# Transformer layer on eight cores: all token sums of a seven-product FFN on VectorE, and one row of means loaded earlier

## The chip, the cores and the metric

The kernel runs on the 8 cores of one Trainium2 chip, each on its own 2048 of the 16384 tokens, with no exchange between them. The metric is the device time of the slowest core in microseconds. A core has TensorE (PE, matmuls), VectorE (DVE), ScalarE (ACT), GpSimd (POOL) and SyncE (SP), which here only issues DMAs.

## What is computed

```python
xn = _layernorm(x)                                   # x: 2 x 8192 x 2048, fp32
x + attn(xn, wq, wk, wv, wo) + ffn(xn, weight)
# attn: q, k, v projections, rope, softmax over the 16 heads of one token, output projection
# ffn:
w_scale = max(mean(abs(weight)), 1e-6)
w_quant = clip(round(weight / w_scale), -1, 1)
a_scale = max(abs(x), axis=-1)
x_quant = clip(round(x * (127 / a_scale)), -127, 127)
y = (x_quant @ w_quant.T) * (w_scale * a_scale / 127)
```

## The kernel before

A core's 2048 tokens are worked in two halves, h = 0 and 1, of 1024. A stage is one matrix product of one half: SQ, SK, SV (projections, each 16 blocks of outputs x 2 blocks of 512 tokens, 16 matmuls a group), SO (output projection, 32 groups) and SF (the FFN). TensorE goes through `STAGES` in order; the last four are SO of half 0, SF of half 0, SO of half 1, SF of half 1. Attention of a half is woven into an earlier stage. Each engine has a program of its own, written in the same order of groups; nothing schedules at run time, and an engine meets the others only at waits on semaphores. A wait stops everything behind it on its engine, SP's queue of DMAs included.

**Quantised tokens.** In an SO stage, for each of 32 tiles (128 features x 512 tokens), GpSimd's `centre_residual` adds the negated mean, a row of 1024 tokens spread over all partitions in the buffer `BA` (`load_row(BA, NEGMEAN, h, d_BA)`), to a residual tile that SP has loaded (`xr_load`). VectorE's `quantise_tile` multiplies by the row in `BB`, rounds and clips into bf16 (`XQ`, the tile R in rows of the trace), and `o_out` adds the projection's bank to the residual. TensorE may start group n only when group n - 4 has left its bank, which is VectorE's `v_ev`.

**Seven products.** The FFN of a half is a 2 x 2 block product done in seven products instead of eight, for 8 batches b of outputs: x11, x12, x21, x22 are the four blocks of the quantised tokens (feature half, token half), and the products m take x11 (m = 2), x22 (5), x4 = x21 - x11 (4), x3 = x12 - x22 (3), x1 = x11 + x22 (1), x6 = x12 + x1 (6), x7 = x21 + x1 (7). A product is 8 matmuls of 128x512. `SEQ` gives their order: the first 21 products (slots 0 to 20) serve b = 0 to 2, namely m = 2 in slots 0 to 2, m = 5 in 3 to 5, m = 4 in 6 to 8, m = 3 in 9 to 11, then (b, m) = (0,1), (1,1), (0,6), (1,6), (0,7), (1,7), (2,1), (2,6), (2,7); after that each batch has its own seven, 2, 5, 1, 4, 3, 7, 6. 56 products in all. In batch 0 each product waits, eighth by eighth (`c`), for the sum that it reads.

**Who sums, before.** VectorE does x4 (after the last tile is quantised, line 872), x1 (line 877, slots 3 to 6) and x6 (line 881, slots 8 to 11), as instructions of 1024 elements, `k` = 0 to 3. GpSimd does x3 (line 1198, eight at slot 0) and x7 (line 1205, slots 6 to 12), as instructions of 512, `c` = 0 to 7.

**Outputs.** For m = 2, ScalarE's `keep_m2` copies the bank to `fbuf[b % 3]` (the third of these is the front half of `BA`); for m = 5 and 1 VectorE adds or subtracts there (lines 894, 898). m = 4 and 3 are scaled into a buffer `tb` (line 912), m = 7 and 6 are added to fbuf and scaled (917, 919). GpSimd's `add_y` (line 1217) adds `tb` to the output tile, and VectorE's output y waits for `add_y` of y - 2. Then SP stores the tile (`out_store`).

**SP in the FFN.** For each slot q, in this order: for even q, the load of unit q/2 + 4 (two products' factors, `f_load`, 512 KB, once unit q/2 - 1 has been used); the store of slot q's output; after b >= 3's last product, residual tiles for the next half; and, behind (b, m) = (6, 6) of half 0, the row of negated means of half 1 into `BA`.

Of the kernel before, what the change touches and what calls it, by code (L numbers as in the profile page):

```python
# [11 lines left out]
ALU = mybir.AluOpType  # L12
# [48 lines left out]
def earlier(h, b):  # L61

    if b >= 3:
        return h * 8 + b - 3
    return None if h == 0 else (6, 7, 5)[b]

# [84 lines left out]
PEAK0_AT = {6 + 2 * k: k for k in range(8)}  # L153
MOM_AT = {10 + (5 * k) // 2: 8 + k for k in range(8)}
PEAK1_AT = {12 + (5 * k) // 2: 8 + k for k in range(8)}


def build_nc():
# [23 lines left out]
    def sem(name):  # L182
        return st.enter_context(nc.semaphore(name))
# [94 lines left out]
    v_t = sem("v_t")  # L278
    g_q = sem("g_q")
    v_x4 = sem("v_x4")  # L280
    g_x3 = sem("g_x3")
    g_x7 = sem("g_x7")
    v_mx = sem("v_mx")
    v_rs = sem("v_rs")
    v_tr = sem("v_tr")
# [82 lines left out]
    def sync_prog(e):  # L368
# [132 lines left out]
        for h in range(2):  # L501
            for s in range(NBATCH):
                if h == 0 or s >= 12:
                    xr_load(h, s)
                if s >= 24 and s % 2 == 0:
                    f_load(h, (s - 24) // 2)
            f_load(h, 4)
            if h == 0:
                e.wait_ge(v_xq, NBATCH)
                load_row(BB, QFACTOR, 1, d_BB)  # L510
            for q, (b, m) in enumerate(SEQ):
                if q % 2 == 0 and q >= 2 and q // 2 + NW - 1 < NPROD // 2:
                    f_load(h, q // 2 + NW - 1)
                if m in Y_AT:
                    out_store(h, Y_AT[m](b))
                if h == 0 and b >= 3 and m == 6:

                    for s in range(XR_AT[b], XR_AT[b + 1]):
                        xr_load(1, s)
                if h == 0 and (b, m) == (6, 6):  # L520

                    e.wait_ge(v_y[2], 6)
                    e.wait_ge(v_y[3], 6)
                    load_row(BA, NEGMEAN, 1, d_BA)
            if h == 0:
                for k in range(4):
                    e.wait_ge(v_y[k], 8)
                load_row(S, YSCALE, 1, d_S)
# [3 lines left out]
    def tensor_prog(e):  # L532
# [40 lines left out]
        def product(h, q):  # L573

            b, m = SEQ[q]
            u = unit(h, SF, q)
            i = h * 8 + b
            bank = M1_BANKS[b % 2] if m == 1 else BANKS[b % 3][m in (5, 3, 6)]
            e.wait_ge(d_f[u % NW], 16 * LOADS[u])
            p = earlier(h, b)  # L580
            if m == 2 and p is not None:
                e.wait_ge(v_y[2], p + 1)
            if m == 5 and p is not None:
                e.wait_ge(v_y[3], p + 1)
            if m == 1 and i >= 2:
                e.wait_ge(v_f, i - 1)

            if m in (2, 5) and b == 0:
                e.wait_ge(a_exp, 2 * NBATCH)
            elif m in (2, 5) and b == 1:  # L590
                e.wait_ge(v_tr, 2 * NBATCH)
                e.wait_ge(a_av, 2 * NBATCH)
            elif m in (2, 5) and b == 2:
                e.wait_ge(v_ev, EVICTED[last(h, SO) - (3 if m == 2 else 2)])
            elif m == 1 and b < 2:
                e.wait_ge(v_ev, EVICTED[last(h, SO) - 1 + b])
            if m == 4:
                e.wait_ge(a_c2, i + 1)
            elif m == 3:
                e.wait_ge(v_e, i + 1)  # L600
            elif m == 7:
                e.wait_ge(v_y[0], i + 1)
            elif m == 6:
                e.wait_ge(v_y[1], i + 1)
            for c in range(8):
                if b == 0:

                    key, of, each, more = {
                        2: (v_xq, NBATCH, 2, 1), 5: (v_xq, NBATCH, 2, 18), 4: (v_x4, 8, 1, 1),
                        3: (g_x3, 8, 1, 1), 1: (v_x1, 8, 1, 1), 6: (v_x6, 8, 1, 1),  # L610
                        7: (g_x7, 8, 1, 1)}[m]
                    e.wait_ge(key, h * of + each * c + more)
                mov = {1: lambda: xsum(h, X1, c), 2: lambda: xblock(h, 0, 0, c),
                       3: lambda: xblock(h, 0, 1, c), 4: lambda: xblock(h, 1, 0, c),
                       5: lambda: xblock(h, 1, 1, c), 6: lambda: xsum(h, X6, c),
                       7: lambda: xsum(h, X7, c)}[m]()
                at = (q % 2) * 1024 + c * 128
                r = e.matmul(bank, W[u % NW][:, at:at + 128], mov,  # L618
                             start=(c == 0 and m in (1, 2, 5)), stop=(c == 7),
                             skip_group_check=True)  # L620
            r.then_inc(p_mm, 1)
# [92 lines left out]
    def vector_prog(e):  # L714
# [146 lines left out]

        def sum_tokens(h, which, k):

            c = slice(2 * k, 2 * k + 2)
            xq = XQ[h][:].rearrange("p (i c n) -> p i c n", i=2, n=HALF)
            xs = XS[h][:, 0:12288].rearrange("p (k c n) -> p k c n", k=3, n=512)
            x11, x12 = xq[:, 0, c, 0:512], xq[:, 0, c, 512:1024]
            x21, x22 = xq[:, 1, c, 0:512], xq[:, 1, c, 512:1024]
            if which == 4:
                if k == 0:  # L870
                    e.wait_ge(v_xq, (h + 1) * NBATCH)
                e.tensor_tensor(x21, x21, x11, ALU.subtract).then_inc(v_x4, 2)
            elif which == 1:
                if k == 0:
                    e.wait_ge(v_xq, (h + 1) * NBATCH)
                    e.wait_ge(p_mm, last(0, SO) + 1 if h == 0 else last(0, SF) + 1)
                e.tensor_tensor(xs[:, X1, c, :], x11, x22, ALU.add).then_inc(v_x1, 2)
            else:
                e.wait_ge(g_x3, 8 * h + 2 * k + 2)
                e.wait_ge(v_x1, 8 * h + 2 * k + 2)  # L880
                e.tensor_tensor(xs[:, X6, c, :], x12, xs[:, X1, c, :], ALU.add
                                ).then_inc(v_x6, 2)

        def ffn_out(h, q):
            b, m = SEQ[q]
            i = h * 8 + b
            A, B = BANKS[b % 3]
            fb = fbuf[b % 3]
            if m == 2:
                return  # L890
            e.wait_ge(p_mm, INDEX[h, SF, q, 0] + 1)
# [55 lines left out]
        for n, (h, stg_, ob, t) in enumerate(GROUPS):  # L947
# [30 lines left out]
            if stg_ in (SQ, SK, SV):  # L978
                if not ON_ACT[n] and n not in (1, 3):
                    evict(n)  # L980
                if stg_ == SV and ob == NOB - 1:
                    row_scale(h, t)
            elif stg_ == SO:
                s = 2 * ob + t
                if s >= 1:
                    o_out(h, s - 1)
                if s == NBATCH - 1:
                    quantise_tile(h, s)
                    o_out(h, s)
            else:  # L990
                if ob == 0:
                    for k in range(4):
                        sum_tokens(h, 4, k)
                ffn_out(h, ob)
                if 3 <= ob < 7:
                    sum_tokens(h, 1, ob - 3)
                if 8 <= ob < 12:
                    sum_tokens(h, 6, ob - 8)

    def scalar_prog(e):  # L1000
        def deviation(a):
# [69 lines left out]
        def keep_m2(h, q):  # L1071
            b, m = SEQ[q]
            i = h * 8 + b
            e.wait_ge(p_mm, INDEX[h, SF, q, 0] + 1)
            if b < 2:

                e.wait_ge(p_av, 2 * NBATCH)
            elif b == 2:
                e.wait_ge(g_d, (h + 1) * NBATCH)
            p = earlier(h, b)  # L1080
            if p is not None:
                e.wait_ge(v_y[2], p + 1)
                e.wait_ge(v_y[3], p + 1)
            e.activation(fbuf[b % 3], BANKS[b % 3][0], AF.Copy).then_inc(a_c2, 1)  # L1084

        def mixed(h, b):
            n = h * NBATCH + b
# [47 lines left out]
    def gpsimd_prog(e):  # L1135
# [56 lines left out]
                e.wait_ge(d_q[1], 16 * (2 * b + 1))  # L1192
                e.tensor_tensor(q22, q12, csum, ALU.add).then_inc(g_q, 1)

        def sum_tokens_3(h, c):

            e.wait_ge(v_xq, h * NBATCH + 2 * c + 18)
            e.tensor_tensor(xblock(h, 0, 1, c), xblock(h, 0, 1, c), xblock(h, 1, 1, c),
                            ALU.subtract).then_inc(g_x3, 1)

        def sum_tokens_7(h, c):

            e.wait_ge(v_x4, 8 * h + c + 1)
            e.wait_ge(v_x1, 8 * h + c + 1)
            e.tensor_tensor(xsum(h, X7, c), xblock(h, 1, 0, c), xsum(h, X1, c), ALU.add  # L1205
                            ).then_inc(g_x7, 1)

        def add_y(h, q):
            b, m = SEQ[q]
            s = Y_AT[m](b)  # L1210
# [13 lines left out]
        for n, (h, stg_, ob, t) in enumerate(GROUPS):  # L1224
# [11 lines left out]
                s = 2 * ob + t  # L1236
                centre_residual(h, s)
            if stg_ == SF:
                if ob == 0:
                    for c in range(8):  # L1240
                        sum_tokens_3(h, c)
                if SEQ[ob][1] in Y_AT:
                    add_y(h, ob)
                if 6 <= ob < 12:
                    sum_tokens_7(h, ob - 6)
                elif ob == 12:
                    sum_tokens_7(h, 6)
                    sum_tokens_7(h, 7)
            u = unit(h, stg_, ob)
            if n + 1 == unit_done(u) and u + NW < len(UNITS) and UNITS[u + NW][1] != SF:  # L1250
                w_load(u + NW)
# [50 lines left out]
```

## Time and profile before

| | us |
|---|---|
| median of 3 runs | 1206.7 (1206.49 to 1207.9) |
| profiled execution | 1206.83 |
| its span, slowest core (0) | 1205.3 |
| spans of the 8 cores | 1195.3 to 1205.3 |
| granted TensorE clock, mean by core | 0.989 to 0.997 |
| busy in the span: TensorE, VectorE, GpSimd, ScalarE | 1159.3, 637.4, 474.2, 295.7 |

The span runs from the first to the last instruction of a core; about 1.5 us lie around it. Busy time is an average over stages with different limits, so it says which engine to look at, and the waits say where.

### The profile page before, as it was taken

The numbers are of one execution on the slowest core, as the hardware profiler recorded it, in microseconds if no ns is written. First come the engines' busy times: TensorE is split into PE (matmuls) and PEld (weight loads), VectorE is DVE, ScalarE is ACT, GpSimd is POOL, SyncE is SP. The second block draws the span as 40 slices with busy tenths as digits, with TensorE's granted clock in tenths as the row PEclk, the third lists the DMA queues.
The fourth block names the chain that finished last, engine by engine and source line by source line (L and its number), as shares of the span: only waits on it lengthen the run. The fifth ranks groups of instructions, "written<-read, shape, count | busy, mean of one in ns | idle before, by whom it ended". The sixth has DMA issues, their size and how long they took to land.

```text
span 1205.3 us, 19136 instructions; the slowest of 8 cores (1195.3 to 1205.3 us)
## 1 busy us (share of the span) xinstructions
PE 1159.3 (96%) x6172; PEld 557.4 (46%) x6172; DVE 637.4 (53%) x945; ACT 295.7 (25%) x826; POOL 474.2 (39%) x430
## 2 busy tenths in 40 slices
PE   3999999999999999999999999999989989999898
PEld 2444444444445555544444445555534434444343
DVE  5568423434445565423323216788774529878544
ACT  5656300000006666400000005555300000000000
POOL 0010012323223545434443424555584434446744
PEclk9999999999999999999999999999999998999999
DMA  9599779999997676798988986665358899543674
GB/s 250 125 228 241 108 143 213 217 206 207 208 185 147 124 151 139 134 193 183 179 174 173 182 156 123 125 121 127 114 158 241 260 215 210 114 128 118 217 238 166
DMA packets 78209, 209.08 MB, mean 173 GB/s; under 512 B 8352, under 2 KB 8480, under 8 KB 76064
## 3 DMA queue, kind: packets, MB, share of 16 engines
q1 hardware_dynamic: 59680, 140.73, 39.8%
q0 software_dynamic: 18432, 67.12, 37.6%
q8 instruction: 53, 0.87, 0.3%
q14 instruction: 44, 0.36, 0.1%
HBM read 243.43 MB, written 31.49 MB: 228 GB/s over the span
## 4 chain that ended last, share of the span: by engine, by line
PE 87%; DMA 6%; POOL 3%; DVE 2%; issue 2%; SPq 0%; POOLq 0%; DVEq 0%
PE mm L569 71%; PE mm L618 4%; PE sc L618 4%; DMA KV<-x 2%; PE tr L618 2%; DMA BA<-rows 2%; POOL R L1205 1%; PE av L618 1%; PE tr L660 1%; PE av L675 1%; PE tr L663 1%; PE sc L644 1%; POOL KV L1217 1%; DMA W<-wq 1%; DMA out<-KV 1%
## 5 line engine op out<-in xcount | busy, mean ns | idle before, releaser
L569 PE MATMUL mm<-R,W 128*128 128x512 bf16 x4096 | 899.2, 380 | 8.0 <-DVE G L926 7.1
L569 PEld LDWEIGHTS mm<-R,W 128*128 128x128 bf16 x4096 | 398.0, 98 | 476.8 <-issue 12.7
L818 DVE CAST KV<-mm 128x512 bf16<-128x512 f32 x64 | 44.2, 691 | 206.1 <-PE mm L569 206.1
L1045 ACT ACTIVATE KV<-mm 128x512 bf16<-128x512 f32 x64 | 38.2, 597 | 384.3 <-PE mm L569 384.3
L1154 POOL TENSOR_TENSOR G<-G,rsum 128x512 bf16<-128x512 bf16 x64 | 66.2, 1035 | 133.8 <-DVE rsum L835 133.8
L1065 ACT ACTIVATE G<-sc,nmax 128x128 bf16<-128x128 f32 x256 | 90.5, 365 | 109.8 <-DVE nmax L826 107.8
L1217 POOL TENSOR_TENSOR KV<-KV,G 128x512 f32<-128x512 f32 x60 | 80.2, 1337 | 82.7 <-DVE G L912 54.0
L1170 POOL TENSOR_TENSOR G<-KV,BA 128x512 f32<-128x512 f32 x60 | 75.7, 1267 | 37.7 <-DMA KV<-xr 18.8
L854 DVE TENSOR_TENSOR G<-G,BB 128x512 f32<-128x512 f32 x64 | 62.5, 977 | 31.4 <-POOL G L1170 31.0
L618 PE MATMUL sc<-R,W 128*128 128x512 bf16 x288 | 66.7, 379 | 10.4 <-POOL R L1205 7.3
L1140 POOL DMA_DIRECT2D W<-wk x32 | 19.1, 596 | 139.2 <-PE mm L569 135.3
L618 PE MATMUL mm<-R,W 128*128 128x512 bf16 x320 | 73.8, 384 | 0.0
L1140 POOL DMA_DIRECT2D W<-wv x32 | 21.7, 677 | 129.6 <-PE mm L569 126.1
L1140 POOL DMA_DIRECT2D W<-wq x32 | 18.0, 563 | 124.8 <-PE mm L569 89.2
L1084 ACT ACTIVATE G<-sc 128x512 f32<-128x512 f32 x6 | 3.6, 597 | 236.4 <-PE sc L618 236.4
L826 DVE TENSOR_REDUCE nmax<-sc 128x4 f32<-128x512 f32 x64 | 44.0, 688 | 31.6 <-PE sc L644 31.3
L1065 ACT ACTIVATION_READ_ACCUMULATOR G<-sc,nmax 128x1 f32 x256 | 52.0, 203 | 0.0
L618 PEld LDWEIGHTS mm<-R,W 128*128 128x128 bf16 x320 | 31.8, 99 | 39.5 <-issue 3.1
L764 DVE TENSOR_TENSOR R<-G,BB 128x512 bf16<-128x512 f32 x32 | 24.8, 777 | 47.4 <-POOL G L1147 47.4
L618 PEld LDWEIGHTS sc<-R,W 128*128 128x128 bf16 x288 | 28.1, 98 | 46.0 <-issue 13.4
L771 DVE TENSOR_REDUCE S<-G 128x1 f32<-128x1024 f32 x32 | 38.8, 1214 | 17.2 <-DMA G<-wf 17.2
L842 DVE COPY G<-tr 128x1024 bf16<-128x1024 bf16 x64 | 43.6, 681 | 4.6 <-PE tr L663 4.5
(102 smaller groups left out, 1079.1 us busy)
## 6 DMA issues: line engine op xcount, KB each, us to landing
W<-wfq SPq DMA_DIRECT2D x56, 512.0 KB, 5.4
G<-wf SPq DMA_DIRECT2D x48, 512.0 KB, 7.8
KV<-x SPq DMA_DIRECT2D x16, 1024.0 KB, 11.5
W<-wq POOLq DMA_DIRECT2D x32, 512.0 KB, 8.6
W<-wk POOLq DMA_DIRECT2D x32, 512.0 KB, 8.3
W<-wv POOLq DMA_DIRECT2D x32, 512.0 KB, 8.3
W<-wo POOLq DMA_DIRECT2D x32, 512.0 KB, 7.4
KV<-xr SPq DMA_DIRECT2D x60, 256.0 KB, 4.2
```

Of the source, the lines that this page charges most:

```text
L569: m = e.matmul(mm[n % 4][:], W[u % NW][:, c * 128:(c + 1) * 128], mov, start=(c == 0), stop=(c == KC - 1))
L618: r = e.matmul(bank, W[u % NW][:, at:at + 128], mov, start=(c == 0 and m in (1, 2, 5)), stop=(c == 7), skip_group_check=True)
L771: e.tensor_reduce(wacc[:, p:p + 1], wf_buf(p), axis=AX.X, op=ALU.add, apply_absolute_value=True).then_inc(v_wa, 1)
L818: e.tensor_copy(qk_out(h, stg_, ob, t), bank_view(n, stg_)).then_inc(v_ev, 1)
L826: e.tensor_reduce(nmax[:, n % 4, :], sc[b % 2][:].rearrange("p (j c) -> p j c", c=128), axis=AX.X, op=ALU.max, negate=True).then_inc(v_mx, 1)
L842: e.tensor_copy(ATV[b % 2], tr[:]).then_inc(v_tr, 1)
L854: e.tensor_tensor(buf, buf, BB[:, t * 512:(t + 1) * 512], ALU.mult).then_inc(v_dq, 1)
L1065: m = e.activation(Abuf[b % 3][:, j * 128:(j + 1) * 128], sc[b % 2][:, j * 128:(j + 1) * 128], AF.Exp, bias=nmax[:, n % 4, j:j + 1], accum ...
L1140: e.dma_start(out=W[u % NW][:], in_=w_in[stg_][ob]).then_inc(d_w[u % NW], 16)
L1154: e.tensor_tensor(A, A, rsum[:, n % 4, :].unsqueeze(2).to_broadcast([128, 4, 128]), ALU.mult).then_inc(g_norm, 1)
L1170: e.tensor_tensor(tb[s % 2 if h else 0], y_tile(s), BA[:, (s % 2) * 512:(s % 2 + 1) * 512], ALU.add).then_inc(g_d, 1)
L1217: e.tensor_tensor(y_tile(s), y_tile(s), tb[y % 2], ALU.add).then_inc(g_y, 1)
```

## The change

All sums of tokens move to VectorE, as instructions of 1024 elements, in the order x4, x3, x1, x6, x7: `SUMS_AT` says which follow `ffn_out` of which slot. Slot 0 has the four of x4 and the first of x3, slots 3 to 5 one of x3 each, slot 6 one of x1, slots 7 to 11 two each (x1 to x7), slot 12 the last of x7. GpSimd keeps only its adds. The semaphores g_x3 and g_x7 become v_x3 and v_x7.

From batch 3 on `fbuf` takes two buffers in turns (`buffer`, `earlier_f`), so that `BA` is free after batch 2, and the row of means of half 1 is asked for behind output (2, 7) of half 0 instead of (6, 6).

```diff
+def buffer(b):
+    return b if b < 3 else (b - 3) % 2
+
+def earlier_f(h, b):
+    if b >= 3:
+        return h * 8 + (b - 3 if b < 5 else b - 2)
+    return None if h == 0 else (7, 6, 2)[b]
...
+_sums = [(m, k) for m in (4, 3, 1, 6, 7) for k in range(4)]
+SUMS_AT = {0: _sums[0:5], 3: _sums[5:6], 4: _sums[6:7], 5: _sums[7:8], 6: _sums[8:9]}
+SUMS_AT.update({7 + i: _sums[9 + 2 * i:11 + 2 * i] for i in range(6)})
...
-                if h == 0 and (b, m) == (6, 6):
+                if h == 0 and (b, m) == (2, 7):
 
-                    e.wait_ge(v_y[2], 6)
-                    e.wait_ge(v_y[3], 6)
+                    e.wait_ge(v_y[2], 3)
+                    e.wait_ge(v_y[3], 3)
                     load_row(BA, NEGMEAN, 1, d_BA)
...
+            elif which == 3:
+                if k == 0:
+                    e.wait_ge(v_xq, (h + 1) * NBATCH)
+                e.tensor_tensor(x12, x12, x22, ALU.subtract).then_inc(v_x3, 2)
+            elif which == 7:
+                e.wait_ge(v_x4, 8 * h + 2 * k + 2)
+                e.wait_ge(v_x1, 8 * h + 2 * k + 2)
+                e.tensor_tensor(xs[:, X7, c, :], x21, xs[:, X1, c, :], ALU.add
+                                ).then_inc(v_x7, 2)
...
-            fb = fbuf[b % 3]
+            fb = fbuf[buffer(b)]
...
-                if ob == 0:
-                    for k in range(4):
-                        sum_tokens(h, 4, k)
                 ffn_out(h, ob)
-                if 3 <= ob < 7:
-                    sum_tokens(h, 1, ob - 3)
-                if 8 <= ob < 12:
-                    sum_tokens(h, 6, ob - 8)
+                for which, k in SUMS_AT.get(ob, ()):
+                    sum_tokens(h, which, k)
...
-            p = earlier(h, b)
+            p = earlier_f(h, b)
...
-                if ob == 0:
-                    for c in range(8):
-                        sum_tokens_3(h, c)
                 if SEQ[ob][1] in Y_AT:
                     add_y(h, ob)
-                if 6 <= ob < 12:
-                    sum_tokens_7(h, ob - 6)
-                elif ob == 12:
-                    sum_tokens_7(h, 6)
-                    sum_tokens_7(h, 7)
```

On VectorE, from slot 7 of the first FFN on, before (a row is line, operation, output <- inputs, shape; L912 is the scaling, L881 an x6 sum, L898 the subtraction of m = 1):

```order
L912 SCALAR_TENSOR_TENSOR G<-tr,wsc,S 128x512
L912 SCALAR_TENSOR_TENSOR G<-mm,wsc,S 128x512
L881 TENSOR_TENSOR R<-R 128x1024
L912 SCALAR_TENSOR_TENSOR G<-sc,wsc,S 128x512
L881 TENSOR_TENSOR R<-R 128x1024
L912 SCALAR_TENSOR_TENSOR G<-av,wsc,S 128x512
L881 TENSOR_TENSOR R<-R 128x1024
L912 SCALAR_TENSOR_TENSOR G<-mm,wsc,S 128x512
L881 TENSOR_TENSOR R<-R 128x1024
L898 TENSOR_TENSOR G<-mm,G 128x512 x2
```

The same stretch of the changed kernel (L939 is now the scaling, L895 an x1 sum, L908 an x6 sum, L903 an x7 sum, L925 the subtraction):

```order
L939 SCALAR_TENSOR_TENSOR G<-tr,wsc,S 128x512
L895 TENSOR_TENSOR R<-R 128x1024 x2
L939 SCALAR_TENSOR_TENSOR G<-mm,wsc,S 128x512
L895 TENSOR_TENSOR R<-R 128x1024
L908 TENSOR_TENSOR R<-R 128x1024
L939 SCALAR_TENSOR_TENSOR G<-sc,wsc,S 128x512
L908 TENSOR_TENSOR R<-R 128x1024 x2
L939 SCALAR_TENSOR_TENSOR G<-av,wsc,S 128x512
L908 TENSOR_TENSOR R<-R 128x1024
L903 TENSOR_TENSOR R<-R 128x1024
L939 SCALAR_TENSOR_TENSOR G<-mm,wsc,S 128x512
L903 TENSOR_TENSOR R<-R 128x1024 x2
```

Where one sum at most stood between two scalings, two stand now, with the x7 sums among them.

On GpSimd, from the end of the first half's projection on, before (L1198 and L1205 are the x3 and x7 sums, L1217 the adds):

```order
L1198 TENSOR_TENSOR R<-R 128x512 x8
L1217 TENSOR_TENSOR KV<-KV,G 128x512
L1205 TENSOR_TENSOR R<-R 128x512
L1217 TENSOR_TENSOR KV<-KV,G 128x512
L1205 TENSOR_TENSOR R<-R 128x512
```

And of the changed kernel, where L1192 is the centring of a tile and L1226 the adds:

```order
L1192 TENSOR_TENSOR G<-KV,BA 128x512 x3
L1226 TENSOR_TENSOR KV<-KV,G 128x512 x3
L1226 TENSOR_TENSOR G<-G 128x512
L1226 TENSOR_TENSOR KV<-KV,G 128x512 x4
L1226 TENSOR_TENSOR G<-G 128x512
```

The adds follow one another with nothing between.

On SP's queue, at the end of the first FFN before (L455 stores, L448 residual tiles, L385 rows):

```order
L455 DMA out<-KV 128x512 x3
L448 DMA KV<-xr 128x512 x2
L385 DMA BA<-rows 128x1024
L455 DMA out<-KV 128x512 x4
L448 DMA KV<-xr 128x512 x4
L385 DMA S<-rows 128x1024
```

And of the changed kernel behind output (2, 7) (L472 stores, L453 factors, L402 rows):

```order
L472 DMA out<-KV 128x512
L453 DMA W<-wfq 128x2x1024
L472 DMA out<-KV 128x512
L402 DMA BA<-rows 128x1024
L453 DMA W<-wfq 128x2x1024 x2
L472 DMA out<-KV 128x512 x2
```

The row has moved from between the last residual tiles and stores to between an output store and the loads of units 15 and 16.

## Rows read from the trace of the kernel before

**Rows 1.** The head of the page and its busy times

```profile
span 1205.3 us, 19136 instructions; the slowest of 8 cores (1195.3 to 1205.3 us)
...
PE 1159.3 (96%) x6172; PEld 557.4 (46%) x6172; DVE 637.4 (53%) x945; ACT 295.7 (25%) x826; POOL 474.2 (39%) x430
```

**Rows 2.** What TensorE waited for: us in total, times, longest

```profile
PE sc L618 <- POOL R L1205: 7.3, 6, 1.7
PE mm L569 <- DVE G L926: 7.1, 1, 7.1
PE sc L618 <- DVE R L881: 3.1, 2, 1.6
...
PE av L618 <- DMA W<-wfq: 0.4, 1, 0.4
```

**Rows 3.** Timeline, TensorE: start, us, instruction, [idle before <- releaser]

```profile
869.59 1.89 PE L618 MATMUL sc<-R,W 128*128 128x512 bf16 x8
...
896.82 0.59 PE L618 MATMUL sc<-R,W 128*128 128x512 bf16 x2 [1.60 <-DVE R L881]
...
918.70 7.07 PE L618 MATMUL sc<-R,W 128*128 128x512 bf16 x32
...
974.52 13.98 PE L569 MATMUL mm<-R,W 128*128 128x512 bf16 x64
995.62 99.63 PE L569 MATMUL mm<-R,W 128*128 128x512 bf16 x448 [7.13 <-DVE G L926]
1095.09 1.89 PE L618 MATMUL sc<-R,W 128*128 128x512 bf16 x8
...
1197.55 1.89 PE L618 MATMUL av<-R,W 128*128 128x512 bf16 x8
```

**Rows 4.** Windows: us, PE, PEld, DVE, ACT, POOL busy, PEclk, DMA share, GB/s

```profile
900.00:910.00 10.00, 6.34 (x20) 2.27 (x20) 4.39 (x6) 0.00 (x0) 8.48 (x8) 0.83 0.69 208
910.00:920.00 10.00, 10.00 (x49) 4.51 (x47) 5.20 (x7) 0.60 (x1) 3.51 (x3) 1.00 0.81 231
970.00:980.00 10.00, 10.00 (x48) 4.58 (x47) 4.31 (x6) 0.00 (x0) 6.06 (x6) 1.00 1.05 195
990.00:1000.00 10.00, 4.38 (x11) 1.61 (x12) 7.19 (x10) 0.00 (x0) 6.03 (x6) 0.55 0.72 180
```

**Rows 5.** Timeline, VectorE, in the head of the first FFN

```profile
874.59 5.72 DVE L872 TENSOR_TENSOR R<-R 128x1024 bf16<-128x1024 bf16 x4
...
884.19 0.74 DVE L912 SCALAR_TENSOR_TENSOR G<-sc,wsc,S 128x512 f32<-128x512 f32 x1
884.85 0.67 DVE L877 TENSOR_TENSOR R<-R 128x1024 bf16<-128x1024 bf16 x1
...
887.42 0.89 DVE L881 TENSOR_TENSOR R<-R 128x1024 bf16<-128x1024 bf16 x1
```

**Rows 6.** Timeline, GpSimd, in the same stretch

```profile
869.78 11.54 POOL L1198 TENSOR_TENSOR R<-R 128x512 bf16<-128x512 bf16 x8
...
887.73 1.71 POOL L1217 TENSOR_TENSOR KV<-KV,G 128x512 f32<-128x512 f32 x1
...
904.44 2.49 POOL L1217 TENSOR_TENSOR KV<-KV,G 128x512 f32<-128x512 f32 x2
```

**Rows 7.** Timeline, SP and GpSimd: the row of means and its first use

```profile
970.12 0.36 SPq L385 DMA_DIRECT2D BA<-rows  x1
...
990.79 2.47 POOL L1170 TENSOR_TENSOR G<-G,BA 128x512 f32<-128x512 f32 x2 [12.15 <-DMA BA<-rows]
```

**Rows 8.** Unit 12's issue, and landings (us, last column) from 873 and 892

```profile
907.51 0.40 SPq L436 DMA_DIRECT2D W<-wfq  x1
...
BB<-rows SPq DMA_DIRECT2D x1, 512.0 KB, 6.2
...
W<-wfq SPq DMA_DIRECT2D x2, 512.0 KB, 6.2
```

**Rows 9.** Timeline, TensorE of core 3: its first FFN starts

```profile
871.10 1.24 PE L618 MATMUL sc<-R,W 128*128 128x512 bf16 x5
```

## Prediction before the run

> **What bounds the kernel now.** First the head of the page [rows 1]: TensorE is busy 1159.3 of 1205.3 us, so only its own waits are worth anything, and the table of what TensorE waited for comes next [rows 2]. Four entries touch the stages of the change: 7.3 us for GpSimd's line 1205 (the x7 sums) and 3.1 us for VectorE's line 881 (x6), both at products of the FFN stages; 7.1 us once for VectorE's line 926, at the second half's output projection; 0.4 us for a tile of factors.
>
> The timeline of TensorE places them [rows 3]. At 64 matmuls in 13.98 us, less the last one's tail of 0.16, a matmul takes 0.216 us, a product of 8 takes 1.727, an FFN of 56 products 96.7, a projection stage of 32 x 16 matmuls 110.5. Measured: 869.59 to 974.52 is 104.9, so the first FFN loses **8.2 us**; 974.52 to 1095.09 is 120.6, the projection loses **10.0**; the second FFN, to 1197.55 + 1.73 = 1199.28, takes 104.2 and loses **7.5**. Together 25.7. The idle times are 7.3 + 3.1 + 0.4 + 7.1 = 17.9 of it. The other 7.8 us are the clock: the window behind the first FFN's waits has 0.83 granted, the one with the 7.13 us wait 0.55 [rows 4], falls from 2.4 towards 1.2 GHz that come each time TensorE has stood idle. That makes some 2.5 us a stage on top of the idle time, and it should go with the waits.
>
> Who is late? In the FFN [rows 5, 6] GpSimd's eight x3 sums take 11.54 us while VectorE's four x4 sums take 1.43 each. Later GpSimd alternates an x7 sum with an add, VectorE's next scaling waits for that add, and x6 and x7 both come late. In the projection, GpSimd idled 12.15 us for the row of means in BA [rows 7]: asked for at 970.12, first used at 990.79, and nothing in the stage could be centred before. That is the chain behind the 7.13 us.
>
> **The change part by part.**
> *x3 and x7 to VectorE.* Removed: 16 sums of 512 on GpSimd per FFN. Added: 8 sums of 1024 on VectorE. Uncontended, such a sum takes 0.67 us; instructions overlap by some 0.07, so I count 0.60, and 0.66 for a scaling, the distance of the starts at 884.19 and 884.85 [rows 5]. If the first x4 sum still starts at 874.6, the five sums of slot 0 end by 877.6 and, one behind each of products 3 to 5, x3's others by 881.4. The first m=3 product starts at 869.59 + 9 x 1.727 = 885.1. So x3 is on time, and before as after nothing waits for it: 0.
>
> The disputed stretch is slots 7 to 11, two sums each beside GpSimd's adds. The trace has no such pair, so I bound it. Line 881 and the add show the engines taking turns [rows 5, 6]: the sum begun at 887.42 took 0.89 and ended at 888.31, the add begun at 887.73 ended at 889.44, 1.13 behind it, while two adds with nothing beside them take 2.49. I model a slot as scaling 0.66, sum 0.60, an add holding back the second sum for 1.1, sum 0.60: 2.96. Product 7 ends at 883.4 and slot 7 starts at 883.5; five slots end at 898.3, slot 12 (subtraction 0.65, last sum 0.60) at 899.5. TensorE, unstalled, starts product 16, the first m=7, at 897.2, and its seventh matmul, which reads that last pair, at 898.5. Stall **1.0 us**. (x6 is done at 893.6, needed at 895.1.) Lower bound, no turns: a slot is 1.86, no stall. Upper bound, each sum at the 1.41 spacing of line 872: a slot is 3.48, the last sum ends at 903.0, stall 4.5. I take 1.0 in each FFN, because line 881 beside this very add is the nearest row; line 872 ran beside back-to-back sums on GpSimd, which are gone.
>
> The row shows turns that cost VectorE 1.1 of an add. The Trainium skill, "SBUF — State Buffer", section "Who interferes with whom", has a VectorE instruction with two SBUF inputs and a GpSimd instruction that reads SBUF exclude each other for the whole instruction. By that rule the hold is the add's full 1.25, a slot 3.11, the last sum ends at 900.3, the stall is 1.8, and the time would be 1.6 us above mine.
>
> *Behind the sums.* At 899.5 VectorE is some 7 us behind product 12. The m=6 and m=7 outputs, two instructions with an add in turn, take by estimate 1.8 (0.7 + 0.66 and part of a hold) where TensorE needs 1.727, so the lag stays a while. Who waits for it: bank reuse at product 21, which starts at 905.9 or later and needs slot 16's first read, about 904; and the SP queue, where loads of factors stand in order behind stores. Before, unit 12 was asked for at 907.51 [rows 8] and used at 918.70 [rows 3], 11.2 us later. Now its load stands behind the store of product 15 (about 904.5), and its product starts at 912.1: margin 7.5 against a landing of 6.2 [rows 8]. It holds, barely: 0 to 2 us, and I take 0.5 for the kernel.
>
> *Buffers.* From batch 3 on two buffers take turns instead of three; batch 5's copy needs batch 3's m=6 read, seven products and 12 us earlier. Nothing.
>
> *The row of means.* It is asked for behind output (2,7), near 912 instead of 970.12. Its waits on v_y are met by the store ahead of it, so SP stands no longer for it; queued behind it is unit 15's load, asked for near 912.4 and used near 922.5, margin 10. The row landed 20 us late at 970, where the DMA share was 1.05; its sister row for BB, in the lighter queue at the FFN's start, took 6.2 [rows 4, 7, 8]. At 910 to 920 the share was 0.81 at 231 GB/s, so its 512 KB are 2.3 us of traffic and unit 15's landing goes from 6.2 to about 8.5: hidden. Upper bound, it lands behind the full 20: a stall of 10 and some 3 of clock. What the move gives: all 10.0 us of the projection. Tile 0's other inputs were asked for long before. VectorE and GpSimd keep pace behind it: after the one wait, TensorE never waited for line 926 again [rows 2], though they had 7 us to catch up.
>
> *Sum.* It is made against the profiled execution, 1206.83 with a span of 1205.3; the median of the runs, 1206.7, is the same. Core 0, the slowest, loses 25.7. Once the waits are gone another core sets the end: core 3 starts its FFN at 871.10, 1.5 later [rows 9]. 871.10 + 96.7 + 110.5 + 96.7, plus core 0's tail of 1205.3 - 1199.28 = 6.0, is 1181.0, and 1.5 around the span make 1182.5. With 2 x 1.0 for x7 and 0.5 for loads: **1185.0 us**.
>
> **The rivals.**
> *A. VectorE becomes the bound of the FFN's head.* Stalls of 4.5 in each FFN: 1182.5 + 9.0 = 1191.5, and 1196.5 if the clock falls with them as it did. For: line 872's 1.43. Against: what ran beside it is gone. 0.14.
> *B. The row starves the factors.* 10 + 3 in the first FFN: 1198. For: 20 us at 970, and SP's strict order. Against: 6.2 for the sister row, with three loads of factors issued right behind it and TensorE not waiting. 0.08.
> *C. The change doesn't do what it says:* the projection waits all the same, for a residual tile or a store in the traffic of 970 to 990, and the 10 us stay: 1195. Against: with the row gone from there that traffic has 512 KB less. 0.05.
> *D. Slower.* Place: the SP queue, batches 2 to 7. Late adds hold stores, stores hold loads of factors, and each unit lands a little after its product is due. A load has 4 units x 3.45 = 13.8 us of lead, less some 3 from product to store; a landing above 10.8 in unit after unit starts it. It decides from 1206.8 - 1182.5 = 24.3 us over 56 units, 0.43 each; at 0.5 the time is 1210.5. Against: 6.2 measured, and the row is once, not per unit. 0.05, of which 0.01 within 0.2%.
>
> **How the numbers follow.** The likeliest, both gaps closed and at most 3 us left in an FFN, has 0.68; its own range is 1181 to 1189. The range starts at 1180.5 (no stall, a slowest core a little earlier) and ends at 1193, which takes in rival A without the clock and leaves out B, C and D, 0.18. Some 0.2% (2.4 us) is what a measurement of this kernel can tell from no change. Faster by more 0.94, within it 0.02, slower 0.04.
>
> **What would show it.** GpSimd has no sum in the FFN. TensorE's table of waits loses lines 926, 881 and 1205 and gains a wait of about 1 us near product 16 on VectorE's x7 sum (none by the lower bound, 4.5 by A). The clock stays at 1.00 in the three windows. The stages last about 98, 110.5 and 98 us. Paired sums on VectorE take 0.67 and 1.7 in turn. The row lands within 6 to 12 us, and TensorE waits under 1 us for factors. I am wrong if there is a wait for factors near product 30 with the row's landing near 20, or if TensorE still idles before the fifth group of the second projection.

## The result and the profile after

The changed kernel takes 1191.2 us (1190.9 to 1191.9, 4 runs) against 1207.3 for the one before on the same chip: ratio 0.9868, 95% interval 0.9851 to 0.9885. Forecast were 1185.0 and a range of 1180.5 to 1193. The gain is 16 us where 22 were forecast, so six microseconds have to be found.

The head of the page after answers to [rows 1]. The slowest core is now 3, as forecast, and GpSimd has 32 instructions less:

```profile
span 1189.3 us, 19090 instructions; the slowest of 8 cores (1183.6 to 1189.3 us)
...
PE 1154.1 (97%) x6172; PEld 556.5 (47%) x6172; DVE 645.1 (54%) x961; ACT 296.0 (25%) x826; POOL 432.2 (36%) x398
```

What TensorE waited for, against [rows 2] (core 3; us in total, times, longest). Lines 586 and 635 are the old 569 and 618, line 903 an x7 sum:

```profile
PE tr L557 <- ACT G L1036: 17.4, 3, 13.3
PE mm L635 <- DMA W<-wfq: 4.4, 2, 3.6
PE sc L635 <- DVE R L903: 2.4, 4, 0.6
```

The three old entries are gone: 7.3, 7.1 and 3.1. The x7 sums cost 2.4, as 1.2 in each FFN. But loads of factors, 0.4 before, now cost 4.4. The timeline puts the waits in place, against [rows 3]:

```profile
869.83 1.89 PE L635 MATMUL sc<-R,W 128*128 128x512 bf16 x8
...
899.03 0.59 PE L635 MATMUL sc<-R,W 128*128 128x512 bf16 x2 [0.54 <-DVE R L903]
900.23 0.59 PE L635 MATMUL sc<-R,W 128*128 128x512 bf16 x2 [0.61 <-DVE R L903]
...
924.00 1.89 PE L635 MATMUL mm<-R,W 128*128 128x512 bf16 x8 [0.72 <-DMA W<-wfq]
...
938.15 12.21 PE L635 MATMUL mm<-R,W 128*128 128x512 bf16 x48 [3.63 <-DMA W<-wfq]
...
974.37 110.67 PE L586 MATMUL mm<-R,W 128*128 128x512 bf16 x512
1084.88 1.89 PE L635 MATMUL sc<-R,W 128*128 128x512 bf16 x8
...
1181.58 1.89 PE L635 MATMUL av<-R,W 128*128 128x512 bf16 x8
```

Read the stages off it. The second projection is 1084.88 - 974.37 = 110.5, one unbroken row of 512 matmuls. The second FFN is 1181.58 + 1.73 - 1084.88 = 98.4. The first FFN is 974.37 - 869.83 = **104.5**, no shorter than core 0's 104.9 before, though the waits at its head fell from 5.3 to 1.2 us. The new waits stand at products 30 and 36. The 3.63 is followed by 48 matmuls in 12.21 us instead of 10.5, and the window there has a lower granted clock, where [rows 4]'s two dips are gone (same columns):

```profile
900.00:910.00 10.00, 9.77 (x46) 4.48 (x47) 9.38 (x13) 0.33 (x1) 5.07 (x4) 1.00 0.78 233
...
925.00:935.00 10.00, 9.52 (x45) 4.12 (x42) 5.32 (x7) 0.27 (x1) 3.83 (x4) 1.00 0.67 192
935.00:945.00 10.00, 6.85 (x24) 2.81 (x25) 1.38 (x2) 0.32 (x1) 1.23 (x1) 0.83 0.91 285
```

Note 925 to 935: TensorE is about to run dry of factors, and the DMA engines are busy only 0.67. That isn't a lack of bandwidth; something isn't asking. SP's queue on core 3 shows what (start, length, instruction, count):

```profile
914.24 0.33 SPq L402 DMA_DIRECT2D BA<-rows  x1
914.66 1.42 SPq L453 DMA_DIRECT2D W<-wfq  x2
917.12 2.07 SPq L472 DMA_DIRECT2D out<-KV  x2
919.29 0.57 SPq L453 DMA_DIRECT2D W<-wfq  x1
926.78 3.02 SPq L472 DMA_DIRECT2D out<-KV  x2
929.95 0.83 SPq L465 DMA_DIRECT2D G<-xr  x2
930.88 0.89 SPq L453 DMA_DIRECT2D W<-wfq  x2
```

and what DMAs issued at 914.2, 914.7 to 916 and 917.1 took to land (last column, us), with SP's own waits for landings of stores from 905 to 946 (us in total, times, longest):

```profile
BA<-rows SPq DMA_DIRECT2D x1, 512.0 KB, 8.2
...
W<-wfq SPq DMA_DIRECT2D x2, 512.0 KB, 9.6
...
out<-KV SPq DMA_DIRECT2D x1, 256.0 KB, 9.6
...
SPq L471 <- DMA out<-KV: 13.1, 3, 5.5
```

The row, units 15 and 16 and then the store of output (3, 4) are asked for within 2.9 us, 1.5 MB and the store behind them. The store lands after 9.6 us. The store of (3, 7) shares its semaphore (`d_out[s % 4]`). SP turns to it at 919.9, has its tile from GpSimd near 921.3, and then stands 5.5 us for that landing, to 926.8; the load of unit 18, next but a few in SP's order, goes out at 930.9. Its product is due at 934.5 and starts at 938.15. Two candidates for the six microseconds: the place of the row close ahead of a store that SP stands for, and the row's traffic itself. Theory S is the first: the row stands close ahead of a store, SP stands for that store's landing, and the loads behind go out late. Rival T is the second: the row's bytes cost the same wherever they come. Rival L is that the lag of VectorE's sums alone does it, without the row. Eleven runs follow to tell them apart.

The VectorE rows of the disputed stretch, against [rows 5]:

```profile
884.12 0.75 DVE L939 SCALAR_TENSOR_TENSOR G<-tr,wsc,S 128x512 f32<-128x512 f32 x1 [0.38 <-PE tr L635]
884.79 2.35 DVE L895 TENSOR_TENSOR R<-R 128x1024 bf16<-128x1024 bf16 x2
...
898.80 0.68 DVE L925 TENSOR_TENSOR G<-mm,G 128x512 f32<-128x512 f32 x1
899.40 0.68 DVE L903 TENSOR_TENSOR R<-R 128x1024 bf16<-128x1024 bf16 x1
```

Five slots from 884.12 to 898.80 are 2.94 each; 2.96 was modelled.

### The profile page after: what moved, and what is told of

Read it like the earlier page. It is cut to its first block, busy times and chain, and to the rows that moved or that the text cites. A ratio compares the mean times of both kernels' runs of the same rounds, so it can differ in the third digit from the quotient of the medians.

```text
span 1189.3 us, 19090 instructions; the slowest of 8 cores (1183.6 to 1189.3 us)
## 1 busy us (share of the span) xinstructions
PE 1154.1 (97%) x6172; PEld 556.5 (47%) x6172; DVE 645.1 (54%) x961; ACT 296.0 (25%) x826; POOL 432.2 (36%) x398
## 4 chain that ended last, share of the span: by engine, by line
PE 91%; DMA 5%; DVE 2%; issue 1%; SPq 1%; POOL 0%; POOLq 0%; DVEq 0%
PE mm L586 73%; PE mm L635 5%; PE sc L635 4%; DMA KV<-x 3%; PE tr L635 2%; PE av L635 1%; PE tr L677 1%; PE av L692 1%; PE tr L680 1%; PE sc L661 1%; DMA out<-KV 1%; DMA W<-wfq 1%; DMA W<-wq 1%; DVE R L903 1%; DVE G L939 0%
## 5 line engine op out<-in xcount | busy, mean ns | idle before, releaser
L1226 POOL TENSOR_TENSOR KV<-KV,G 128x512 f32<-128x512 f32 x60 | 78.7, 1312 | 116.7 <-DVE G L939 83.0
L1192 POOL TENSOR_TENSOR G<-KV,BA 128x512 f32<-128x512 f32 x60 | 75.7, 1268 | 32.1 <-DVE R L876 16.2
```

The source lines that it names most:

```text
L1192: e.tensor_tensor(tb[s % 2 if h else 0], y_tile(s), BA[:, (s % 2) * 512:(s % 2 + 1) * 512], ALU.add).then_inc(g_d, 1)
L1226: e.tensor_tensor(y_tile(s), y_tile(s), tb[y % 2], ALU.add).then_inc(g_y, 1)
```

## The experiments

The runs were made in three groups on chips where the kernel before took 1208.5, 1211.2 and 1207.0, up to 4 us from the 1207.3 above; ratios are therefore what to compare, and stage lengths.

**1. The sums alone.**

```diff
-                if h == 0 and (b, m) == (2, 7):
+                if h == 0 and (b, m) == (6, 6):
...
-            fb = fbuf[buffer(b)]
+            fb = fbuf[b % 3]
...
-            p = earlier_f(h, b)
+            p = earlier(h, b)
```

> Only the sums move to VectorE; the row of means and the buffers of the FFN stay as before. Theory S (store behind the row: the row and two loads of factors behind it hold back the store of output (3, 4), SP stands for that store's landing, and unit 18's load is asked for 8 us late): without the row at that place the first FFN lasts about 98 us (96.7 and 1.2 for x7), TensorE has no wait for factors near products 30 and 36, the second projection loses its 10 us as before; time 1194, 1192 to 1196. Rival L (the lag of VectorE behind TensorE alone makes stores and loads late): the waits of 1 to 4 us for factors near products 30 and 36 stay, the first FFN lasts 101 to 104.5, time 1197 to 1200.

Measured 1197.1 us, ratio 0.9901 (0.9879 to 0.9923). The first FFN lasts 98.1 to 98.5 us on seven cores and 100.0 on one (2), the second projection 117 to 121. On seven cores there is no wait for factors near products 30 and 36, with the same sums and the same lag on VectorE; on core 2 there is one of 0.69 us at product 36. So the lag alone, rival L, doesn't make the waits of 0.8 to 3.6 us that all eight cores of the changed kernel have there. The time missed its range (1192 to 1196) and lies in rival L's; the stages decide, because they are those of theory S. Some 1.2 us of the excess are the chip, and in the profiled run, 1198.4, the slowest core began its FFN at 874.9, the others between 869.3 and 871.2. What TensorE of that core waited for:

```profile
PE mm L586 <- DVE G L953: 5.5, 1, 5.5
...
PE sc L635 <- DVE R L903: 2.4, 4, 0.6
```

**2. The row alone.**

```diff
 # the kernel before, with buffer() and earlier_f() as in the change
-                if h == 0 and (b, m) == (6, 6):
+                if h == 0 and (b, m) == (2, 7):
```

> Only the row is asked for early, with two buffers from batch 3 on; the sums stay on both engines as before. Theory S: the row costs TensorE time only where a store follows close behind it. Here the store of (3, 4) follows some 6 us behind the row (before: 917.3 and 923.1), not 2.9 us, so the price is under 2 us; the first FFN lasts 105 to 107, the projection 110.5, time 1197 to 1199. Rival T (the row's own traffic takes the room of the loads, wherever it stands in the first FFN): the same 4 to 6 us are lost as in the changed kernel, first FFN 109 to 111, time 1201 to 1203.

Measured 1199.5, ratio 0.9929 (0.9909 to 0.9949), half a microsecond above theory S's range. The projection is 110.5 to 110.7 on every core. The first FFN is 103.8 to 104.8 on six cores, against 104.0 to 105.5 before: there the row costs nothing. On cores 6 and 7 it is 106.5 and 109.7, the second as rival T had it, with waits for factors of 1.8 and 2.1 us late in the stage, some 36 us and more after the row was asked for. On core 7 SP had stood 5.3 us for the landing of a store just before; whether the row had a part in that, no run here separates. Rival T, the bytes cost the same anywhere, is out as a rule for all cores. On core 0:

```profile
918.19 0.33 SPq L397 DMA_DIRECT2D BA<-rows  x1
918.62 1.15 SPq L448 DMA_DIRECT2D W<-wfq  x2
923.51 0.35 SPq L467 DMA_DIRECT2D out<-KV  x1
```

The store of (3, 4) comes 5.3 us behind the row, not 2.9, and landed in 5.7:

```profile
out<-KV SPq DMA_DIRECT2D x1, 256.0 KB, 5.7
```

The store of (3, 4) goes out 2.6 us behind the end of its product in both kernels. The store of (2, 7), and with it the row, goes out 3.7 us behind its product here and 6.2 in the changed kernel, where VectorE is still behind with its outputs. The lag pushes the row towards the store.

**3. No row.** Half 1 is centred with what BA holds; that part of the computation is left out.

```diff
-                if h == 0 and (b, m) == (2, 7):
-                    e.wait_ge(v_y[2], 3)
-                    e.wait_ge(v_y[3], 3)
-                    load_row(BA, NEGMEAN, 1, d_BA)
...
-                e.wait_ge(d_BA, 32 + 16 * h)
+                e.wait_ge(d_BA, 32)
```

> The changed kernel without the load of the second half's row of means and without the wait for it; the second half is centred with what BA holds. This is the row's whole price. Theories S and T alike: no wait for factors near products 30 and 36, first FFN 98, time 1185 to 1186.5. Rival L: the waits stay, time 1189 to 1191.

Measured 1187.7, ratio 0.9835 (0.9811 to 0.9858), a microsecond over the range, on a chip where the kernel before is 1.2 us slower too. The stages are as expected, 97.9 to 98.3, 110.5 to 110.7 and 98.0 to 98.2 on all eight cores, with no wait for factors. In this kernel the row is the whole of the new cost: 104.5 - 98.2 = 6.3 us on core 3, and 1.9 to 5.5 on the others.

**4. Eight semaphores for the stores.**

```diff
+    def key(s):
+        return s % 4 + 4 * (s >= 16)
...
-                e.wait_ge(d_out[s % 4], 16 * (stored[h, s] - 1))
+                e.wait_ge(d_out[key(s)], 16 * (stored[h, s] - 1))
```

> The changed kernel with eight semaphores for the output stores instead of four, so that SP never waits for a store of the same batch to land. Nothing else moves. Theory S: unit 18's load is asked for near 923 instead of 930.9, the wait of 1 to 3.6 us at product 36 and the clock's fall behind it go, 0.5 to 1 us at product 30 (unit 15, right behind the row) stays; first FFN 99 to 100, time 1186 to 1187.5. Rival T (bandwidth): the load is asked for earlier but lands as late, the first FFN stays over 101, time 1189 to 1191.

Measured 1189.6, ratio 0.9839 (0.9818 to 0.9860), above theory S's range and inside rival T's; the interval overlaps those of the changed kernel (0.9851 to 0.9885, and 0.9837 to 0.9869 in experiment 9), so the time alone doesn't show a gain, and the trace has to. SP no longer stands for a landing; on core 3 unit 18 is asked for at 924.9 instead of 930.9:

```profile
917.05 2.08 SPq L476 DMA_DIRECT2D out<-KV  x2
...
921.36 2.40 SPq L476 DMA_DIRECT2D out<-KV  x2
923.92 0.88 SPq L469 DMA_DIRECT2D G<-xr  x2
924.90 0.93 SPq L457 DMA_DIRECT2D W<-wfq  x2
```

But it lands after 10.5 us, not 7.4, and a wait of 1.48 us is left at product 36:

```profile
W<-wfq SPq DMA_DIRECT2D x1, 512.0 KB, 10.5
```

```profile
935.64 10.52 PE L639 MATMUL mm<-R,W 128*128 128x512 bf16 x48 [1.48 <-DMA W<-wfq]
```

The window 925 to 935, where the DMA share was 0.67, now has 1.00 at 287 GB/s. The first FFN lasts 98.6 to 100.4 us. So both theories hold in part: of core 3's 6.3 us, 4.1 are gone with SP's stand, among them the fall of the clock that came only behind the long wait (10.52 for the 48 matmuls here, 12.21 there), and the rest is traffic. As a split that is rough, because a core's share scatters: core 3 of the changed kernel had 104.5 in one trace and 99.5 in experiment 9. The means of the eight cores are steadier: 101.5 and 100.9 for the changed kernel, 99.4 with eight semaphores, 98.1 without the row. By them the row costs some 3 us, and the semaphores take back half of it or a little more.

**5. The sums further forward,** four semaphores again. VectorE stood idle 1.93 us before slot 3's output in the changed kernel; eight sums fit in slot 0.

```diff
-SUMS_AT = {0: _sums[0:5], 3: _sums[5:6], 4: _sums[6:7], 5: _sums[7:8], 6: _sums[8:9]}
-SUMS_AT.update({7 + i: _sums[9 + 2 * i:11 + 2 * i] for i in range(6)})
+_many = {0: 8, 3: 1, 4: 1, 5: 1, 6: 1, 7: 1, 8: 2, 9: 1, 10: 1, 11: 2, 12: 1}
+SUMS_AT, _at = {}, 0
+for _q, _n in _many.items():
+    SUMS_AT[_q] = _sums[_at:_at + _n]
+    _at += _n
```

> The changed kernel with its sums further forward: slot 0 of the FFN takes eight (x4 and x3), slots 3 to 7, 9, 10 and 12 one each, slots 8 and 11 two. Only two pairs meet an add of GpSimd instead of five. Theory: in the changed kernel a pair costs one hold of 1.1, so the last x7 sum ends 3 to 5 us earlier and both waits of 0.5 to 0.6 on it go in both FFNs (second FFN 96.9 instead of 98.2); VectorE's lag ends sooner, the store of (2, 7) and the row behind it go out 2 to 4 us earlier, further from the store of (3, 4), and the waits for factors near products 30 and 36 fall under 1.5 us. Time 1184.5 to 1187. Rival T (the row's bytes alone make the wait): the 1.2 us per FFN go, the waits for factors stay at 1.5 to 4, time 1188 to 1190.

Measured 1186.6, ratio 0.9803 (0.9786 to 0.9820), on a chip with a slower kernel before. The waits on x7 are gone: the second FFN is 96.5 to 96.7, exactly 56 products. The first FFN is 96.7 to 99.7: six cores still wait 0.5 to 2.8 us for factors, most of it at product 44 and later. Core 3 has no wait in it; there the row goes out at 912.62 and the store of (3, 4) 5.2 us later:

```profile
912.62 0.33 SPq L405 DMA_DIRECT2D BA<-rows  x1
913.04 1.40 SPq L456 DMA_DIRECT2D W<-wfq  x2
917.78 2.08 SPq L475 DMA_DIRECT2D out<-KV  x2
```

and that store takes to land (last column, us):

```profile
out<-KV SPq DMA_DIRECT2D x1, 256.0 KB, 5.9
```

The same row, the same units behind it, the same store: 9.6 us to land at a distance of 2.9, 5.9 at 5.2 (5.7 at 5.3 in experiment 2, 6.2 with no row there in experiment 1).

**6. Both, sums forward and eight semaphores.**

> Sums in front as in the run before, and eight semaphores for the stores, so that SP never waits for a store of the same batch to land. Both causes of late loads are smaller: first FFN 97 to 98.5, second 96.9, projection 110.5; time 1183.5 to 1185.5. Rival T: a wait of 0.5 to 1.5 us for factors near product 36 stays, as with eight semaphores alone; time 1185.5 to 1187.

Measured 1184.4, ratio 0.9785 (0.9770 to 0.9801). All eight cores run the three stages at 96.5 to 96.8, 110.5 to 110.7 and 96.5 to 96.7. Of these three stages nothing is left in TensorE's table; it begins with waits of earlier ones:

```profile
PE tr L564 <- ACT G L1043: 17.1, 3, 12.8
PE mm L593 <- DMA W<-wq: 2.3, 2, 1.2
```

**7. The row behind (4, 6)** in the changed kernel, when VectorE has long caught up.

```diff
-                if h == 0 and (b, m) == (2, 7):
+                if h == 0 and (b, m) == (4, 6):
```

> The changed kernel with the row of means asked for behind output (4, 6) instead of (2, 7), some 22 us later, when VectorE has caught up. Theory S (the lag and the row have to come together, the store lands late and SP stands for it): waits near products 30 and 36 go and nothing takes their place beyond what the kernel with the row early and the old sums showed on two cores (2 us late in the stage); first FFN 98.2 to 100.5, projection 110.5, time 1186 to 1188.5. Rival T (traffic: from batch 3 on residual tiles are loaded too, and the DMA share is 0.9): the 512 KB cost 3 to 6 us of waits for factors near products 44 to 50 instead, time 1189 to 1193.

Measured 1192.4, ratio 0.9851 (0.9836 to 0.9867): no better than the changed kernel, out of the range of theory S and inside that of rival T. The first FFN lasts 100.3 to 104.4. So the sentence that the lag and the row have to come together was wrong. Both ways in which the row costs time are seen. On core 6 it now stands behind two residual tiles and directly ahead of units 22 and 23, and 1.5 us ahead of the store of (5, 4):

```profile
940.39 0.89 SPq L465 DMA_DIRECT2D KV<-xr  x2
941.43 0.38 SPq L402 DMA_DIRECT2D BA<-rows  x1
941.91 0.89 SPq L453 DMA_DIRECT2D W<-wfq  x2
942.95 2.47 SPq L472 DMA_DIRECT2D out<-KV  x2
...
953.82 1.82 SPq L472 DMA_DIRECT2D out<-KV  x2
```

Landings of unit 22 and of the store (last column, us), and TensorE's wait for factors at product 44:

```profile
W<-wfq SPq DMA_DIRECT2D x1, 512.0 KB, 9.9
...
out<-KV SPq DMA_DIRECT2D x1, 256.0 KB, 10.8
...
952.24 2.85 PE L635 MATMUL mm<-R,W 128*128 128x512 bf16 x8 [3.23 <-DMA W<-wfq]
```

The wait of 3.23 us ends at 952.24, before SP's stand for the store does (953.8). What it waits for is unit 22, asked for at 941.9 directly behind the row, with nothing in between to stand for: that is rival T's price. SP's stand is paid at the next unit behind it, 25, for product 50. On core 0, where unit 22 cost only 0.56, SP stands until 951.8, asks for unit 25 at 955.2, and TensorE gets it late:

```profile
951.82 0.96 SPq L472 DMA_DIRECT2D out<-KV  x2
...
955.21 0.89 SPq L453 DMA_DIRECT2D W<-wfq  x2
...
962.34 1.89 PE L635 MATMUL av<-R,W 128*128 128x512 bf16 x8 [1.77 <-DMA W<-wfq]
```

Cores 4, 5 and 7 wait 1.5 to 1.9 us there too. And cores 2, 5 and 6 wait 0.45, 1.56 and 0.98 us at product 36, before the row is asked for at all. So a part of rival L holds: with four semaphores the lag alone can make unit 18 late on single cores (four of the sixteen in experiments 1 and 7, none in 3); with the row ahead of it, it was late on all eight, and on six in experiment 9.

**8. Sums forward, eight semaphores, row behind (4, 6).**

> Sums in front, eight store semaphores and the row behind (4, 6) together. If the costs are independent: first FFN 97 to 98, second 96.9, projection 110.5, time 1183 to 1185; no better than with the row behind (2, 7) if the lag was all that made that place bad, and up to 3 us worse if the traffic of batch 4 is the fuller one.

Measured 1185.0, ratio 0.9790 (0.9773 to 0.9807). The first FFN is 96.5 to 98.5, three cores waiting 0.8 to 1.3 us for factors. Without SP's stand that place costs little too; behind (2, 7) stays the quieter one.

**9 to 11. The changed kernel, run 6 again, and the kernel before with eight semaphores,** on one chip.

> The changed kernel once more, on the chip of the next two, so that they stand against it directly. All theories: ratio to before 0.985 to 0.988; first FFN 100 to 104.5, with a wait for factors near product 36 on every core, its size set by when the store of (3, 4) lands.

> Sums in front and eight store semaphores, again, beside the changed kernel: ratio to before 0.977 to 0.980, no wait for factors in the first FFN on at least six cores, 0.6 to 0.9% faster than the changed kernel.

> The kernel before with eight store semaphores and nothing else. If SP's stand for landing stores mattered only with a row close ahead of them, nothing is gained: ratio 0.998 to 1.002, stalls at x6, x7 and the row as before. If it was a cost of its own the time falls by more than 0.2%.

Measured 1189.7, ratio 0.9853 (0.9837 to 0.9869); 1183.1, ratio 0.9800 (0.9786 to 0.9814); 1206.9, ratio 0.9997 (0.9987 to 1.0006). The version of run 6 is 0.5% faster than the changed kernel on the same chip, a little under the 0.6 expected, and 2.0% faster than the one before. In the changed kernel the waits near product 36 were 0.9 to 2.7 us on six cores this time, 0.15 or none on two (1 and 2), and the first FFN was 98.9 to 103.0, under the expected 100 on four cores. So "on every core" was too much: the size scatters. Eight semaphores alone bring the old kernel nothing, though SP stands for landings there too (8.9 us in six waits on core 0 in the first FFN, the longest 2.9): there such stands cost nothing. That the wider margin of the loads behind them is the reason is argued from the trace, not shown by a run.

## Why the prediction was right in its direction and 6 us too low

**What bounds the kernel, and the losses.** Right. The three stage losses of 8.2, 10.0 and 7.5 us, read from starts against 0.216 us a matmul, are what there was to win: run 6 wins all of them, and 1184.4 and 1183.1 stand by the 1182.5 worked out for no stall at all. That the clock's 7.8 us would go with the waits held as well: the projection is one row of 512 matmuls, and the granted clock fell again (0.83) only behind the new wait of 3.63 us.

**Sums on VectorE, 1.0 us a stage.** Right in mechanism and nearly in size: 2.94 against 2.96 a slot, last sum ended at 900.1 against 899.5, the waits 1.15 and 1.2. The bounds were 0 and 4.5. The row of the changed kernel shows a pair of sums in 2.35 us and the add between them at 1.58, so the second sum is held some 1.1. By the Trainium skill, "SBUF — State Buffer", section "Who interferes with whom", the hold would be the full instruction and the stall 1.8: the trace agrees that the two engines take turns, and its measured 1.2 lies nearer the shorter hold.

**x3, buffers, bank reuse: nothing.** Right; none of them appears in TensorE's waits.

**Loads behind stores, "0 to 2 us, and I take 0.5 for the kernel".** This step failed, and the next one with it. The lag was seen (stores late, and no core waits at product 24), but it was under-sized: the m = 7 and m = 6 outputs took 1.96 us each in the lag, 904.01 to 905.97, where 1.8 was estimated, and unit 12 went out at 906.08 and not near 904.5. Its margin was 6.7 us, not 7.5, and it landed in 4.4. What wasn't followed is what the lag does to the queue: it delays the row, but not the store of (3, 4), which is on time again, so that the store comes close behind the row.

**The row of means: "hidden", 8.5 us for unit 15.** Mis-sized, and by a chain that had no term. Unit 15 landed after about 9.6 us, had 8.6 us of margin on core 3 instead of 10, and cost 0.2 to 0.95. The larger part goes by another road: row and two loads, then a store that takes 9.6 us instead of about 6, then SP standing for it through the shared semaphore, then unit 18 asked for 6 us late, then 3.63 us of idle TensorE and a slower clock. On core 3 that is 6.3 us, on the others 1.9 to 5.5 (run 3). The text listed whom the row's waits hold up on SP and which load is queued behind it, but not the wait of the stores two places further. Rival B had the right loser, the factors, with the wrong link (unit 15 behind a landing of 20 us; it was 8.2) and twice the price.

**What the move gives, 10.0 us.** Right: 110.5 to 110.7 on every core, in all runs that move the row.

**The sum.** Measured less forecast, in the profiled execution: core 3 began its FFN 1.3 us earlier than assumed (869.83 against 871.10), the first FFN was 6.3 longer than 98.2, the second 0.7 longer than 97.7, and 0.1 lies around the span: 5.9 us, 1190.9 against 1185.0. That core 3 would set the end held, though it owes it to the new wait rather than to a later start.

**Rivals.** None of A, C and D came as described; D had the link that counted, stores that hold loads of factors, but through late adds in unit after unit and not through one landing that SP stands for. Of the signs, "TensorE waits under 1 us for factors" (4.4 on core 3) and "about 98" for the first FFN failed. That the time still lies in the range is luck: the range was drawn to cover rival A's stalls, and the same room happened to cover the cost of a cause that had 0.08.

## What to carry to other kernels

When a transfer is moved within an in-order queue, don't ask only which load stands behind it: follow every wait in the queue after it, above all waits for a landing, and put each at the time that the changed kernel will have, not the old one. A low DMA share just ahead of a wait for a DMA (0.67 here) is a reason to look whether the queue stood, before bandwidth is blamed; but once it no longer stood, the share went to 1.00 and a wait of 1.5 us was left. Spare semaphores cost nothing here (ratio 0.9997 on the old kernel) and helped only where margins had gone: the changed kernel's worst first FFN was 104.5 and 103.0 us with four of them, 100.4 with eight, and 96.8 and 96.9 with the sums forward as well.

## What was not expected of the hardware

The landing of one 256 KB store moved from 5.7 and 5.9 us to 9.6 when the same 1.5 MB ahead of it was asked for 2.9 instead of 5.2 to 5.3 us earlier; that is more than the 2.4 us of difference in the head start. What part of it is core 3's neighbours, asking for their rows at the same time, no run here separates. Why cores 2 and 3 (and on another chip 4 to 7) had the longest waits is open too.
